# Non-local attention block in fp32r pieces: reordered prologue (waits of GpSimd, low parts on VectorE, earlier residual rows, q projection in place of filler matmuls)

## The edit

All of it acts in half-steps 0 and 1 and ahead of them; from half-step 2 on each engine's order is what it was. GpSimd makes the low part of the fourth x chunk of half-step 1 only once three low parts of z are written, and those of half-step 2 once all seven are. VectorE splits all of g before k, takes the three z blocks that lie in `x_bot` first, and in half-step 0 makes the low parts of the transposed probabilities, of the first attention blocks and of the pooled x, which GpSimd made before. `x_bot` and both `x_top` are fetched ahead of the x chunks, as soon as z is split. In half-step 1 the filler matmuls on zeros (`keep_busy`) are replaced by the last chunk of the q projection, taken up from behind P6, and VectorE makes its sums ahead of three of the four transposes. ScalarE's order follows.

```diff
--- before.py
+++ after.py
@@ -265,7 +265,7 @@
                     if begun(turn, s, 1):
                         sp.wait_ge(bot_stored[j], upto(turn, s, 16, 0))
                     else:
-                        sp.wait_ge(z_ready, 7)
+                        sp.wait_ge(z_ready, 3)
                     sp.dma_start(x_bot[:, 2 * j:2 * j + 2, :], x_v[image_of(turn, s), s % 2, :, TB + 2 * j:TB + 2 * j + 2, :]).then_inc(
                         bot_loaded[j], 16)
 
@@ -299,9 +299,10 @@
                 load_x(0, 2, c)
 
             def step(turn, s):
+                if not begun(turn, s, 2):
+                    return step_begun(turn, s)
                 load_top(turn, s)
-                if begun(turn, s, 1):
-                    load_bot(turn, s - 1)
+                load_bot(turn, s - 1)
                 if exists(turn, s, 3):
                     for c in range(CH - 1):
                         load_x(turn, s + 3, c)
@@ -311,6 +312,20 @@
                     load_x(turn, s + 3, CH - 1)
                 if begun(turn, s, 1):
                     store_bot(turn, s - 1)
+
+            def step_begun(turn, s):
+                if s == 0:
+                    load_top(turn, 0)
+                    load_bot(turn, 0)
+                for c in range(CH - 1):
+                    load_x(turn, s + 3, c)
+                if s:
+                    store_top(turn, s - 1)
+                load_x(turn, s + 3, CH - 1)
+                if s:
+                    store_bot(turn, s - 1)
+                else:
+                    load_top(turn, 1)
 
             steps(sp, step)
             last = FIRST + TAIL - 1
@@ -418,14 +433,11 @@
                 act.wait_ge(z_loaded[p], 16)
                 hi_z(i, x_bot[:, p, :], -1.0 if i == A22N else 1.0)
             hi_x(0, 2, 0)
-            for n, i in enumerate((S1, S3)):
+            for n, i in enumerate((S1, S3, S2, S4)):
                 act.wait_ge(z_sum, n + 1)
                 hi_z(i, z_sums(n))
             act.wait_ge(phi_bias_ready, 1)
             hi_k(0)
-            for n, i in ((2, S2), (3, S4)):
-                act.wait_ge(z_sum, n + 1)
-                hi_z(i, z_sums(n))
             hi_x(0, 2, 1)
 
             def exps(turn, s):
@@ -457,10 +469,11 @@
                 act.wait_ge(z_ready, 7)
                 copy_att(turn, s)
                 hi_att(turn, s, 0)
+                hi_pooled(turn, s + 2, pooled[:, :, :])
                 normalize(turn, s + 1)
                 hi_att(turn, s, 1)
                 hi_att(turn, s, 2)
-                hi_pooled(turn, s + 2, pooled[:, :, :])
+                bias_bot(turn, s)
 
             def step_even(turn, s):
                 more, next_x = exists(turn, s, 1), exists(turn, s, 2)
@@ -497,7 +510,8 @@
                     hi_x(turn, s + 2, 0)
                 if next_x:
                     hi_x(turn, s + 2, 1)
-                bias_bot(turn, s - 1)
+                if begun(turn, s, 2):
+                    bias_bot(turn, s - 1)
                 if next_x:
                     hi_pooled(turn, s + 2, pooled[:, :, :])
                     hi_x(turn, s + 2, 2)
@@ -558,7 +572,10 @@
                 difference(T1, B12, B11)
                 pool.wait_ge(t_done, upto(turn, s, 4, 1))
                 difference(T2, B22, T1)
-                lo_att(turn, s, 0)
+                if begun(turn, s, 1):
+                    lo_att(turn, s, 0)
+                else:
+                    pool.wait_ge(att_ready, 1)
                 pool.wait_ge(t_done, upto(turn, s, 4, 2))
                 difference(T4, T2, B21)
                 difference(T3, B22, B12)
@@ -570,18 +587,19 @@
             lo_x(0, 1, 1)
             pool.wait_ge(xp_ready, 2)
             lo_x(0, 1, 2)
+            pool.wait_ge(z_ready, 3)
             lo_x(0, 1, 3)
+            pool.wait_ge(z_ready, 7)
             lo_x(0, 2, 0)
             lo_x(0, 2, 1)
 
             def step_first(turn, s):
                 lo_x(turn, s + 2, 2)
-                lo_pt(turn, s)
+                pool.wait_ge(pt_ready, 1)
                 lo_x(turn, s + 2, 3)
                 blocks(turn, s)
                 lo_att(turn, s, 1)
                 lo_att(turn, s, 2)
-                lo_pooled(turn, s + 2)
 
             def step(turn, s):
                 if not begun(turn, s, 1):
@@ -719,12 +737,11 @@
                                     raw(xp[HI][:, :, MH:]), ALU.subtract).then_inc(xp_ready, 1)
             lo_q(0, 0)
             sum_z()
-            for p in range(PIECES // 2):
+            for p in range(PIECES):
                 lo_weights(G, p)
             dve.wait_ge(phi_bias_ready, 1)
             lo_k(0)
-            for p in range(PIECES // 2, PIECES):
-                lo_weights(G, p)
+            lo_z((0, 1, 6))
 
             def max_scores(turn, s):
                 for b in range(2):
@@ -744,20 +761,30 @@
 
             def step_first(turn, s):
                 max_scores(turn, s)
-                lo_z((0, 1, 2))
+                lo_z((2, 3))
                 invert(turn, s)
-                lo_z((3, 4))
+                lo_z((4, 5))
+                pool_ahead(turn, s, 0)
                 transpose_probs(turn, s, 0)
                 transpose_probs(turn, s, 1)
                 lo_v(image_of(turn, s))
                 lo_q(turn, s + 1)
                 transpose_probs(turn, s, 2)
                 transpose_probs(turn, s, 3)
-                lo_z((5, 6))
                 max_scores(turn, s + 1)
-                for c in range(CH):
+                dve.wait_ge(pt_hi, 1)
+                nc.vector.tensor_tensor(flat(pt[LO]), flat(pt_raw), raw(flat(pt[HI])), ALU.subtract).then_inc(pt_ready, 1)
+                for c in range(1, CH):
                     pool_ahead(turn, s, c)
                 invert(turn, s + 1)
+                dve.wait_ge(att_hi, 1)
+                a, b = SPLITS[0]
+                nc.vector.tensor_tensor(att[LO][:, a:b, :], att_f[:, a:b, :], raw(att[HI][:, a:b, :]),
+                                        ALU.subtract).then_inc(att_ready, 1)
+                dve.wait_ge(xp_hi, 3)
+                nc.vector.tensor_tensor(xp[LO][:, :, :MH], pooled[:, :, :], raw(xp[HI][:, :, :MH]),
+                                        ALU.subtract).then_inc(xp_ready, 1)
+                pool_ahead(turn, s + 1, 0)
 
             def step_even(turn, s):
                 max_scores(turn, s)
@@ -795,19 +822,20 @@
                     add(turn, s - 1, C11)
                     add(turn, s - 1, V_BOT)
                 else:
-                    dve.wait_ge(pt_ready, 1)
                     transpose_probs(turn, s, 0)
                     add(turn, s - 1, A_TOP)
+                    pool_ahead(turn, s, 1)
+                    pool_ahead(turn, s, 2)
+                    add(turn, s - 1, U_TOP)
+                    pool_ahead(turn, s, 3)
+                    add(turn, s - 1, C11)
+                    add(turn, s - 1, V_BOT)
+                    add(turn, s - 1, C22)
                     transpose_probs(turn, s, 1)
-                    add(turn, s - 1, U_TOP)
-                    add(turn, s - 1, C11)
-                    pool_ahead(turn, s, 0)
-                    pool_ahead(turn, s, 1)
-                    add(turn, s - 1, V_BOT)
-                    pool_ahead(turn, s, 2)
-                    pool_ahead(turn, s, 3)
-                transpose_probs(turn, s, 2)
-                add(turn, s - 1, C22)
+                    transpose_probs(turn, s, 2)
+                if begun(turn, s, 2):
+                    transpose_probs(turn, s, 2)
+                    add(turn, s - 1, C22)
                 transpose_probs(turn, s, 3)
                 add(turn, s - 1, C12)
                 if exists(turn, s, 1):
@@ -903,8 +931,8 @@
                                         (S1, T1, o_v, True), (S3, T3, o_x, False), (S4, B22, o_v, False),
                                         (A22N, T4, o_x, False))[group]
                 reads = (None, None, A_TOP, None, U_TOP, V_BOT, C22)[group]
-                if not begun(turn, s, 1):
-                    pe.wait_ge(z_ready, group + 1)
+                if not begun(turn, s, 1) and group == P1:
+                    pe.wait_ge(z_ready, 7)
                 if group == P1:
                     pe.wait_ge(att_ready, upto(turn, s, 3, 1))
                 elif group == P6:
@@ -960,9 +988,10 @@
                 pe.wait_ge(exp_done, upto(turn, s, NT, NT))
                 project_out(turn, s - 1, P2)
                 if second:
-                    keep_busy(a_bank[0], 12)
+                    project_q(turn, s + 1, 3)
                 project_out(turn, s - 1, P6)
-                project_q(turn, s + 1, 3 if second else 2)
+                if not second:
+                    project_q(turn, s + 1, 2)
                 project_out(turn, s - 1, P5)
                 project_out(turn, s - 1, P7)
                 if not second:
```

## What the kernel has to compute

```python
# x (32, 1024, 32, 32); theta, phi, g weights (256, 1024); z weight (1024, 256), all fp32
q = einsum('bchw,dc->bdhw', x, theta_w) + theta_b        # 256 x 1024 per image
xpool = maxpool2(x)                                      # 2x2, 256 positions
k = einsum('bchw,dc->bdhw', xpool, phi_w) + phi_b
v = einsum('bchw,dc->bdhw', xpool, g_w) + g_b
p = softmax(einsum('bdn,bdm->bnm', q, k) * 256 ** -0.5, axis=-1)
vp = einsum('bdm,bnm->bdn', v, p)
out = einsum('bdhw,cd->bchw', vp, z_w) + z_b + x
```

## Where the time went without the edit

| | before |
|---|---|
| median of 3 runs | 2065.04 us (2064.6 to 2065.43) |
| the profiled execution's own time | 2064.01 us |
| its span in the trace | 2061.0 us |
| TensorE busy | 2035.9 us (99%), 17816 matmuls |
| VectorE busy | 1558.4 us (76%) |
| ScalarE busy | 1299.3 us (63%) |
| GpSimd busy | 1374.8 us (67%) |
| granted TensorE clock, mean | 0.996 |

### Profiler output for the unedited kernel

The page is one execution under the profiler, slowest core; times in us unless marked ns, Lnnn a source line. Parts: engine busy times, 40 slices in busy tenths (PEclk is TensorE's granted clock), DMA queues, the critical chain, the costliest instruction groups (busy, mean ns, idle before and its releaser), DMA issues.

```text
span 2061.0 us, 49045 instructions
## 1 busy us (share of the span) xinstructions
PE 2035.9 (99%) x17816; PEld 2032.3 (99%) x17816; DVE 1558.4 (76%) x2620; ACT 1299.3 (63%) x2228; POOL 1374.8 (67%) x833
## 2 busy tenths in 40 slices
PE   8899999999999999999999999999999999999997
PEld 8899999999999999999999999999999999999997
DVE  8787777787777877777877778777778777787765
ACT  6666566666666665666766666656666656666653
POOL 4676666776676766667766667766677666677643
PEclk9999999999999999999999999999999999999999
DMA  6656556656566565566565665555665655655635
GB/s 225 202 174 206 177 200 224 205 185 214 170 213 234 175 208 183 187 224 218 179 214 173 204 233 180 207 193 178 219 231 170 212 176 209 224 194 193 206 102 183
DMA packets 212907, 407.27 MB, mean 198 GB/s; under 512 B 12688, under 2 KB 15760, under 8 KB 212880
## 3 DMA queue, kind: packets, MB, share of 16 engines
q1 hardware_dynamic: 212736, 406.90, 58.2%
q10 hardware_dynamic: 144, 0.01, 0.0%
HBM read 272.64 MB, written 134.22 MB: 197 GB/s over the span
## 4 chain that ended last, share of the span: by engine, by line
PE 95%; DVE 3%; POOL 1%; DMA 1%; issue 1%; ACT 0%; SPq 0%; DVEq 0%; POOLq 0%
PE bank L835 94%; DVE pt_raw L652 1%; DMA x<-x 1%; POOL x_split_lo L534 0%; DVE x_top L670 0%; DVE x_bot L670 0%; DVE g_lo L616 0%; POOL att_lo L552 0%; POOL att_f L547 0%; DVE pooled L624 0%; PE bank L842 0%; ACT probs L441 0%; DVE att_f L683 0%; DVE att_f L681 0%; POOL pt_lo L544 0%
## 5 line engine op out<-in xcount | busy, mean ns | idle before, releaser
L534 POOL TENSOR_TENSOR x_split_lo<-x,x_split_hi 128x1024 fp32r<-128x1024 f32 x255 | 614.8, 2417 | 248.5 <-ACT x_split_hi L338 242.5
L835 PE MATMUL bank<-x_split_hi,theta_hi 128*128 128x256 f32 x2048 | 566.6, 277 | 3.5 <-POOL x_split_lo L534 1.9
L835 PE MATMUL bank<-x_split_lo,theta_hi 128*128 128x256 f32 x2048 | 566.5, 277 | 0.0
L835 PE MATMUL bank<-x_split_hi,theta_lo 128*128 128x256 f32 x2048 | 566.4, 277 | 0.0
L835 PE MATMUL bank<-att_hi,z_hi 128*128 128x256 f32 x1792 | 496.6, 277 | 8.3 <-DVE x_bot L670 4.9
L835 PE MATMUL bank<-att_hi,z_lo 128*128 128x256 f32 x1792 | 495.7, 277 | 0.0
L835 PE MATMUL bank<-att_lo,z_hi 128*128 128x256 f32 x1792 | 495.6, 277 | 0.0
L652 DVE STREAM_TRANSPOSE pt_raw<-probs 32x256 f32<-32x256 f32 x1024 | 446.0, 436 | 20.7 <-ACT probs L441 4.1
L670 DVE TENSOR_TENSOR x_top<-bank,x_top 128x512 f32<-128x512 f32 x512 | 334.6, 687 | 73.2 <-PE bank L835 68.9
L835 PEld LDWEIGHTS bank<-x_split_hi,theta_hi 128*128 128x128 f32 x2048 | 385.5, 188 | 3.9 <-issue 3.9
L552 POOL TENSOR_TENSOR att_lo<-att_f,att_hi 128x512 fp32r<-128x512 f32 (+1 forms) x192 | 282.8, 1479 | 159.6 <-ACT att_hi L377 159.6
(11 more groups left out here) (71 smaller groups left out, 4339.8 us busy)
## 6 DMA issues: line engine op xcount, KB each, us to landing
x<-x SPq DMA_DIRECT2D x256, 512.0 KB, 3.9
x_top<-x SPq DMA_DIRECT2D x128, 512.0 KB, 6.9
x_bot<-x SPq DMA_DIRECT2D x128, 512.0 KB, 5.2
out<-x_top SPq DMA_DIRECT2D x128, 512.0 KB, 3.6
out<-x_bot SPq DMA_DIRECT2D x128, 512.0 KB, 6.5
x_top<-theta_wt SPq DMA_DIRECT2D x4, 256.0 KB, 5.6
x_top<-g_wt SPq DMA_DIRECT2D x4, 256.0 KB, 5.3
x_bot<-z_wt SPq DMA_DIRECT2D x4, 256.0 KB, 5.9
```

The lines of the kernel that those rows point to most:

```text
L534: nc.gpsimd.tensor_tensor(flat(lo), flat(x_chunk(s, c)), raw(flat(hi)), ALU.subtract).then_inc(x_ready, 1)
L835: last = nc.tensor.matmul(dst, stationary(a), moving(b), start=start and n == 0, stop=stop and n == len(PRODUCTS) - 1, skip_group_check=re ...
```

## Measured

Run time stayed within half a per cent, down by 0.45%.

The changed kernel took 2055.12 us, the median of 5 executions (2051.81 to 2058.26), beside 2064.60 us for the kernel before (2064.09 to 2065.43): ratio 0.9955, 95% interval 0.9941 to 0.9968. That is 9.5 us won. 2059.0 us was forecast, and the range ended at 2055.5 us. The trace is of the slowest of the five executions (2058.26 us, span 2056.5 us), 4.5 us shorter than the span before.

What follows compares the result with a forecast made beforehand. TensorE was taken to bound the kernel, leaving only its prologue idling to win: 2.0 + 1.2 + 4.9 + 1.0 = 9.1 us, less 3 us given back, 6 us won. Forecast 2059.0 us, range 2055.5 to 2062.5.

Steps and rivals of the forecast that it cites:

- the step from the prologue's sum to the kernel's time: Whole kernel: TensorE never waits in steady state, so time is won only in the prologue and stays won, 6 us.
- The sum: Prologue: gains of 2.0 + 1.2 + 4.9 + 1.0 = 9.1 us, less 3 us given back, make 6 us won.
- The pause: Before k: GpSimd paused, VectorE's sums shrink by about 4 us and TensorE's 2.0 us wait for k's low part goes.
- Rows fetched earlier end the 3.2 us wait: Bottom sums: rows about 25 us earlier end the 3.2 us wait and 1.7 us of half clock, 4.9 us together.
- VectorE makes the low parts: Attention: VectorE, some 2 us early, makes the low part itself, ending TensorE's 1.2 us wait for transposed probabilities' low part.
- The filler: Twelve matmuls on zeros become useful work: 1.2 us as listed, about 1.0 us net.
- What is given back: New waits: 1 to 2 us before the sixth output group, about 2 us before attention; 3 us given back.

## Review

### Why the prediction was wrong

The direction was right, the size too small: 6 us were forecast, 9.0 to 9.5 us measured (2064.60 to 2055.12 us, and 2063.36 to 2054.32 us in a second comparison), 0.4 us beyond the end of the range. The main cause of the gain is that VectorE runs ahead of TensorE in the prologue, above all because GpSimd pauses while VectorE makes the z sums. With the pause alone taken back the kernel took 2060.02 us, 5.7 us more; with VectorE's old order of sums and transposes in half-step 1 alone, 2057.44 us, 3.1 us more; with two low parts alone back on GpSimd, 2056.44 us, 1.8 to 2.1 us more. These add up to more than 9 us, as each was taken back from a kernel that had all the others. What failed is the step from the prologue's sum to the kernel's time: the sum of 6 us holds for the prologue, and some 3 us of the measured gain lie in none of its terms (**The sum**, below). The products of the output projection run in the order P1, P2, P6, P5, P7, P3, P4, and the second attention, that of half-step 1, follows them.

**The pause: right in mechanism, and worth more than its term in the new order.** GpSimd was to pause while VectorE makes the z sums, and this was to remove the 2.0 us that TensorE waited for k; they are gone. The sums beside GpSimd's subtractions take 2.89 and 2.88 us, without them 0.68 us each. The Trainium skill, "SBUF — State Buffer", section "Who interferes with whom", says that a VectorE instruction with two SBUF inputs contends with a GpSimd instruction that reads SBUF. The trace agrees with its 2.89 against 0.68 us. But the new order puts all of g ahead of k, which is free only with short sums: without the pause TensorE waited 3.3 us for k and then ran 16 matmuls at half clock, 1.6 us more. So in the new order the pause carries 5.7 us by the runs, 4.9 of it seen in the trace, where its term was 2.0.

**Rows fetched earlier end the 3.2 us wait: wrong in cause.** The forecast was that bottom residual rows fetched some 25 us earlier (21 us in the trace) end TensorE's 3.2 us wait for their sum and the half clock behind it. With the rows fetched late again the kernel took 2053.99 us, the same as with early rows, and the old wait did not come back. In the kernel before the rows were biased by 77.5 us, while the sum that TensorE waited for ran at 82.50 us, behind two pools and a transpose:

```profile
78.31 2.33 DVE L624 TENSOR_REDUCE pooled<-x 128x256 f32<-128x1024 f32 x2
80.67 1.79 DVE L652 STREAM_TRANSPOSE pt_raw<-probs 32x256 f32<-32x256 f32 x4
82.50 1.29 DVE L670 TENSOR_TENSOR x_bot<-bank,x_bot 128x512 f32<-128x512 f32 x2
```

With VectorE's old order and early rows, TensorE waited 3.6 us before P4 and then ran at half clock. The wait and its clock (3.2 us and 1.6 us) are gone from the changed kernel as forecast, but by VectorE's order and not by the rows.

**VectorE makes the low parts: right, but two waits were left out.** VectorE was to make low parts that GpSimd made before, and so end a wait of 1.2 us. The sum took those 1.2 us, which are the wait for the transposed probabilities and not for the attention's low part, and left out the wait before P1 for the latter, 0.9 us, and one of 0.2 us for g's, which the trace of before showed too:

```profile
PE bank L835 <- POOL att_lo L552: 0.9, 1, 0.9
PE bank L835 <- DVE g_lo L616: 0.2, 1, 0.2
```

With both low parts on GpSimd again 1.1 and 0.9 us of waiting came back and the kernel took 1.8 to 2.1 us more.

**The filler: not shown.** Twelve matmuls on zeros, replaced by useful ones, were to give 1.0 us. In the trace they stood for 0.94 us (70.42 to 71.36). With filler and late rows back on top of the low parts the kernel took 2056.93 us against 2056.44 us, inside the spread. TensorE waits for VectorE in either form, 0.8 us before P6 with the filler and 1.8 us before P3 without.

**What is given back: 1 us too little.** New waits of 1 to 2 us before P3 and 2 us before the second attention were forecast, 3 us in the sum; the traces show 1.8 and 2.2 us, 4.0 together.

**The sum.** From the traces, the stretch up to the second attention: waits gone 2.0 + 0.2 + 1.2 + 0.9 + 3.2 = 7.5, filler 0.9, half clock 1.6, together 10.0, less 4.0 of new waits: 6.0. The forecast of 6 us thus holds for this stretch, partly by luck: 1.1 us of waits left out and 1.0 us too little given back cancel. The second attention started 6.3 us earlier (85.86 for 92.16 us) in the execution of 2054.92 us, and that this is so near 6.0 is luck too. The kernel before had a half-clock stretch at 15.1 to 18.5 us, ahead of everything that changed, and this execution had none (some 1.6 us, an estimate from 16 matmuls); against that it waited 3.9 us for x and its pooled part at the top where the one before waited 3.6, and some 220 more of its matmuls followed each other at 0.118 instead of 0.113 us (1.0 us).

```profile
10.00:20.00 10.00, 8.14 (x58) 7.97 (x57) 10.00 (x9) 7.92 (x10) 8.66 (x4) 0.83 0.93 321
...
10.00:20.00 10.00, 8.17 (x70) 8.00 (x70) 10.00 (x8) 8.44 (x10) 8.79 (x4) 1.00 0.97 327
```

The step of the prediction that failed is its first: that time is to be won in the prologue alone, so that the prologue's 6 us are the kernel's. From the second attention to the last one the rest did take the same time in these two executions, to 0.01 us, for the 6.30 us are still there:

```profile
2035.32 0.35 PE L835 MATMUL bank<-pt_hi,vt_hi 128*128 128x256 f32 x1 [2.01 <-issue]
...
2029.02 0.36 PE L863 MATMUL bank<-pt_hi,vt_hi 128*128 128x256 f32 x1 [2.01 <-issue]
```

Behind it the one before had another half-clock stretch, at 2035.8 to 2039.2 us (1.6 us), which the other lacked, and 1.2 us more outside its span (2064.01 less 2061.0, against 2054.92 less 2053.1): 6.3 + 1.6 + 1.2 = 9.1 us. Other executions of the kernel before mostly had about 1.8 us outside the span, so those 1.2 us are not the change's.

The medians do not rest on that one pair: in the second comparison the spans' medians are 2061.6 and 2052.5 us, 9.1 us apart. Over all executions with a recorded clock, the mean granted clock was 0.9967 before (30 of them) and 0.9976 after (10). The difference, 0.0009 of 2055 us or 1.9 us, is little more than the 1.6 us of half clock that the 6.0 us contain already. The time outside the span was on average 2.0 us before and 1.8 us after. Some 2.5 to 3 us of the measured gain are therefore assigned to no step, and their cause stays open: whether the change alters TensorE's pace at full clock, or the executions just differ. A range 7 us wide around a forecast from one trace was also too narrow for kernels whose executions differ by 6 to 8 us (2058.90 to 2066.52 us before, 2051.81 to 2058.26 us after).

### What to carry to other kernels

Where an engine's operation takes four times its usual time, look at what the engine that reads the same memory beside it does at that moment, and count in the order too: an operation that is cheap alone can carry a whole chain behind it. A late sum is late by its last delay: compare the time at which each of its inputs is ready with its start before crediting an earlier load. Waits that come after the point changed must be worked out in order, one from the other, and a filler removed ahead of a wait for another engine may buy nothing. A sum of waits read from one trace is the worth of these waits; where executions of one kernel differ by more than the sum, compare several executions of both before giving the whole difference to it.

### What the runs showed of the hardware

Executions of one and the same kernel differ in TensorE's rate more than in its late waits. With equal late waits of 1.8 and 2.2 us, one execution of the changed kernel had four half-clock stretches of 3.4 us (three in the prologue, one in the tail) and another none of these, and their spans were 2056.5 and 2053.1 us. In the traces each fall in the prologue and at this point of the tail came within 1.6 us behind a wait, but not every wait was followed by one: the same wait of 2.0 us in the tail, behind 28 filler matmuls, was followed by half clock (matmuls every 0.21 us, the lower level of 1.2 GHz) in four of the eight traces and not in the other four. The Trainium skill, "TensorE: Matmul & The Clock Gate", section "Terms", puts the cost at the throttled time times the share of clock missing; 3.4 us at half clock would then cost 1.7 us, an estimate from that page, and the trace agrees with 16 matmuls at 0.213 us in place of 0.114 us, 1.6 us.

There is a second, smaller difference at full granted clock: from 130 to 140 us one execution of the changed kernel issued 91 matmuls and the other 87, with no wait in either. Between 100 and 140 us the trace of the kernel before and four of the seven of the changed kernel and its variants show the lower rate (172 or 173 matmuls in 20 us), three the higher (179), and from 160 to 200 us all show 178 or 179. Over 60 us this is worth some 2 us, as much as a whole term of the sum; what sets it these runs do not show.
